# Finer first loads, six x buffers and 4 KB copy packets in an attention and feed-forward layer

## The diff under test

The weights for V and K come in three parts (columns 0 to 511, 512 to 767, 768 to 1023), the last part first, with V and K units to match; x tiles 2 to 6 are issued behind the arrival of single parts. The x buffers number six, not three, from tile 14 on. The order of the vector work on the first three tiles changes, and ScalarE takes one square root ahead of the first. The part with columns 0 to 511 is issued after the ninth V operand, not the fourth. The 2 MB copy of x into the output waits for Wq's arrival. The 14 copies in HBM are cut into pieces of 4 KB read (2 KB written).

```diff
--- before.py
+++ after.py
@@ -46,7 +46,7 @@
 
 
 
-SLOT_OF = [i % 7 if i < 14 else (i - 14) % 3 for i in range(NKT)]
+SLOT_OF = [i % 7 if i < 14 else (i - 14) % 6 for i in range(NKT)]
 SLOT_NEXT = [next((j for j in range(i + 1, NKT) if SLOT_OF[j] == SLOT_OF[i]), None) for i in range(NKT)]
 SLOT_USE = [sum(SLOT_OF[j] == SLOT_OF[i] for j in range(i + 1)) for i in range(NKT)]
 
@@ -64,10 +64,19 @@
     return v_units(kt, 1) + (k_units(kt // 4, 1) if kt % 4 == 0 else [])
 
 
+def part(P):
+    return 0 if P < 4 else P // 2 - 1
+
 
 AFTER = [[] for _ in range(NKT)]
-for _i in range(2, NKT):
+for _i in range(6, NKT):
     AFTER[_i] = tile_units(33 - _i)
+for _t in range(4):
+    AFTER[_t + 1] = [("V", 31 - _t, 6, 8)]
+AFTER[4] = AFTER[4] + k_units(7, 1)[:2]
+AFTER[5] = [("V", 31, 4, 6), ("V", 30, 4, 6)]
+AFTER[6] = [("V", 29, 4, 6), ("V", 28, 4, 6)] + AFTER[6]
+AFTER[7] = AFTER[7] + k_units(7, 1)[2:]
 AFTER[31] = AFTER[31] + tile_units(1) + tile_units(0)
 for _m in range(9):
     AFTER[9 + _m] = AFTER[9 + _m] + v_units(31 - _m, 0) + {3: k_units(7, 0), 7: k_units(6, 0), 8: k_units(5, 0)}.get(_m, [])
@@ -231,7 +240,7 @@
     ws = sb("ws", [128, 64], F32, TAB_AT + 2848)
     idb = sb("idb", [128, 128], BF16, TAB_AT + 3104)
     st = sb("st", [128, 4, 16], F32, TAB_AT + 3360)
-    eps = sb("eps", [128, 1], F32, TAB_AT + 3616)
+    eps = sb("eps", [128, 2], F32, TAB_AT + 3616)
     xin = [sb(f"xin{i}", [128, 1024], F32, DYN_AT + 4096 * i if i < 3 else XIN_AT + 2048 + 4096 * (i - 3))
            for i in range(7)]
     xnb = [sb(f"xnb{i}", [128, 1024], BF16, DYN_AT + 12288 + 2048 * i if i < 2 else XIN_AT) for i in range(3)]
@@ -281,8 +290,8 @@
 
     l_cv = sem("l_cv")
     l_x = [sem(f"l_x{i}") for i in range(7)]
-    l_wv = [sem(f"l_wv{i}") for i in range(2)]
-    l_wk = [sem(f"l_wk{i}") for i in range(2)]
+    l_wv = [sem(f"l_wv{i}") for i in range(3)]
+    l_wk = [sem(f"l_wk{i}") for i in range(3)]
     l_wq, l_wo = sem("l_wq"), sem("l_wo")
     l_w12 = [sem(f"l_w12{i}") for i in range(NW12)]
     l_ho = [sem(f"l_ho{i}") for i in range(NHO)]
@@ -296,7 +305,7 @@
     l_q = {k: [sem(f"l_q{k}{i}") for i in range(2)] for k in QW}
     l_o = [[sem(f"l_o{hf}_{i}") for i in range(2)] for hf in range(2)]
 
-    s_idf, s_sel, s_idb = sem("s_idf"), sem("s_sel"), sem("s_idb")
+    s_eps, s_idf, s_sel, s_idb = sem("s_eps"), sem("s_idf"), sem("s_sel"), sem("s_idb")
     s_bn, s_ag, s_sd, s_rc, s_ap = sem("s_bn"), sem("s_ag"), sem("s_sd"), sem("s_rc"), sem("s_ap")
     s_tr, s_ev, s_xv, s_u, s_ue = sem("s_tr"), sem("s_ev"), sem("s_xv"), sem("s_u"), sem("s_ue")
     s_tab, s_ones = sem("s_tab"), sem("s_ones")
@@ -367,7 +376,9 @@
                     e.wait_ge(s_ue, n - 4)
                 if kind == "V":
                     kt, pa, pb = a, b, c
-                    e.wait_ge(l_wv[pa // 4], 16)
+                    e.wait_ge(l_wv[part(pa)], 16)
+                    if part(pa) != part(pb - 1):
+                        e.wait_ge(l_wv[part(pb - 1)], 16)
                     q = XV_OF[n]
                     e.wait_ge(s_xv, q + 1)
                     for d in range(8):
@@ -376,7 +387,7 @@
                 else:
                     P, cb = a, b
                     t0, t1 = max(4 * cb, PK0[P]), 4 * cb + 4
-                    e.wait_ge(l_wk[P // 4], 16)
+                    e.wait_ge(l_wk[part(P)], 16)
                     e.wait_ge(s_ev, 32 - 4 * cb)
                     o = bank[:, 0:(t1 - t0) * 128].rearrange("p (h m) -> p h m", h=2)
                     c0 = (t0 % 16) * 64
@@ -530,6 +541,8 @@
             e.wait_ge(s_ag, i + 1)
             e.activation(s[:, 14:15], s[:, 13:14], AF.Sqrt, bias=eps[:, 0:1], scale=1.0).then_inc(s_sd, 1)
 
+        e.wait_ge(s_eps, 1)
+        e.activation(eps[:, 1:2], eps[:, 0:1], AF.Sqrt, bias=0.0, scale=1.0)
         e.wait_ge(l_cv, 16)
         for i in range(3):
             deviation(i)
@@ -681,12 +694,13 @@
         def ones_at(k0, k1):
             return ones[:, VOFF[k0] // 130:VOFF[k1] // 130, :, :]
 
-        e.memset(eps[:, :], EPS)
+        e.memset(eps[:, 0:1], EPS).then_inc(s_eps, 1)
         e.memset(idf[:, :], 1.0).then_inc(s_idf, 1)
-        for i in range(3):
-            statistics(i)
-        for i in range(2):
-            normalise(i)
+        statistics(0)
+        statistics(1)
+        normalise(0)
+        statistics(2)
+        normalise(1)
         for i in range(NKT):
             if i + 2 < NKT:
                 normalise(i + 2)
@@ -912,11 +926,12 @@
         e.wait_ge(s_sel, 1)
         e.tensor_copy(idb[:, :], idf[:, :]).then_inc(s_idb, 1)
 
-        def load_kv_weights(hf):
-            c = slice(512 * hf, 512 * hf + 512)
-            e.dma_start(Wv[:, :, c], WD["Wv"][:, c].rearrange("(d p) j -> p d j", p=128)).then_inc(l_wv[hf], 16)
-            e.dma_start(Wk[:, :, c], WD["Wk"][:, c].rearrange("(d p) j -> p d j", p=128)).then_inc(l_wk[hf], 16)
-
+        def load_kv_weights(k):
+            c = (slice(0, 512), slice(512, 768), slice(768, 1024))[k]
+            e.dma_start(Wv[:, :, c], WD["Wv"][:, c].rearrange("(d p) j -> p d j", p=128)).then_inc(l_wv[k], 16)
+            e.dma_start(Wk[:, :, c], WD["Wk"][:, c].rearrange("(d p) j -> p d j", p=128)).then_inc(l_wk[k], 16)
+
+        load_kv_weights(2)
         load_kv_weights(1)
         for q, (n, kt) in enumerate(VUNITS):
             e.wait_ge(s_ev, 32 - kt)
@@ -924,9 +939,7 @@
                 e.wait_ge(s_u, VUNITS[q - 4][0] + 1)
             e.tensor_copy(XV[q % 4].rearrange("p d (h r) -> p d h r", h=2),
                           xn_at(kt).rearrange("p h d r -> p d h r")).then_inc(s_xv, 1)
-            if q == 3:
-                e.wait_ge(l_wv[1], 16)
-                e.wait_ge(l_wk[1], 16)
+            if q == 8:
                 load_kv_weights(0)
             if q - 4 >= 0 and VUNITS[q - 4][0] + 1 < OTHER_HALF_DONE <= VUNITS[q - 3][0] + 1:
                 e.wait_ge(s_u, OTHER_HALF_DONE)
@@ -952,6 +965,10 @@
             c = 16 * (int(k[1]) - 1)
             e.dma_start(QW[k][J % 2][:, :, :], slab[:, c:c + 16, :]).then_inc(l_q[k][J % 2], 16)
 
+        def copy_slab(to, of, s):
+            e.dma_start(to.rearrange("p (a c) n -> a p (c n)", a=4),
+                        of.rearrange("p (a c) n -> a p (c n)", a=4)).then_inc(s, 16)
+
         def after_fill(f):
             kind, k = FILL[f]
             j = k // 2
@@ -961,9 +978,9 @@
                     load_gated(j + NW12)
                 if j % 5 == 1 and j < 5 * 2 * NCAST:
                     c = j // 5
-                    e.dma_start(h1_d[c], h1sl[c % NCAST + 16 * (c // NCAST)]).then_inc(l_h1, 16)
+                    copy_slab(h1_d[c], h1sl[c % NCAST + 16 * (c // NCAST)], l_h1)
                 if j % 5 == 3 and j < 40:
-                    e.dma_start(w3_d[j // 5], w3sl[j // 5]).then_inc(l_w3[j // 5], 16)
+                    copy_slab(w3_d[j // 5], w3sl[j // 5], l_w3[j // 5])
             elif kind == "wo" and k >= 24:
                 if k == 24:
                     e.wait_ge(l_cp, 16 * 8)
@@ -1024,11 +1041,14 @@
             e.dma_start(xin[SLOT_OF[i]][:, :], xk[31 - i]).then_inc(l_x[SLOT_OF[i]], 16)
 
         e.dma_start(cv[:, :], cvec).then_inc(l_cv, 16)
-        for i in range(4):
-            load_x(i)
+        load_x(0)
+        load_x(1)
+        e.wait_ge(l_wv[2], 16)
+        load_x(2)
+        load_x(3)
+        e.wait_ge(l_wk[2], 16)
+        load_x(4)
         e.wait_ge(l_wv[1], 16)
-        load_x(4)
-        e.wait_ge(l_wk[1], 16)
         load_x(5)
         load_x(6)
         for i in range(NKT):
@@ -1039,6 +1059,7 @@
         def load_residual(w):
             e.dma_start(XA[w % NXA][:, :], xT[w % 8][:, w // 8 * 512:w // 8 * 512 + 512]).then_inc(l_xr[w % NXA], 16)
 
+        e.wait_ge(l_wq, 16)
         for fo in range(8):
             e.dma_start(out[fo][:, 1536:2048], xT[fo][:, 1536:2048]).then_inc(l_cp, 16)
         e.wait_ge(s_u, NU)
```

## The program it belongs to

```python
xn = layernorm(x)                      # x: (4, 4096, 1024) f32
# attention, 16 heads of 64, ALiBi bias
q, k, v = heads(xn @ Wq + bq), heads(xn @ Wk + bk), heads(xn @ Wv + bv)
p = softmax(q @ k.T / 8 + slope[h] * (key - query))
attn = (p @ v) @ Wo + bo
# feed-forward, 1024 -> 4096 -> 4096 -> 4096 -> 1024
h = silu((xn @ w1.T) * s1) * ((xn @ w2.T) * s2)
h = gelu((h @ h1.T) * sh1)
h = gelu((h @ h2.T) * sh2)
out = x + attn + (h @ w3.T) * s3
```

## The kernel as it stood

| what | value |
|---|---|
| median of 3 runs | 2820.66 us (2817.15 to 2825.74) |
| the profiled execution: time / span of its slowest core | 2843.19 us / 2841.6 us |
| spans of the 8 cores | 2810.3 to 2841.6 us |
| busy TensorE matmul / VectorE / ScalarE / GpSimd | 98% / 51% / 45% / 11% |
| chain that ended last | 93% TensorE, 2% DMA, 2% issue |
| packets under 8 KB, of 137515 | 136784 |
| one 512 KB x tile, issue to landing | 6.4 us |
| one copy of h1 / w3, issue to landing | 21.0 / 19.4 us |

### Profiler output for the unedited kernel

One profiled execution on the slowest core, in us unless ns is written; L12 is line 12 of the kernel. 1 busy time (PEld: TensorE's weight loads), 2 busy tenths in 40 slices (PEclk: granted clock), 3 DMA queues, 4 the chain that ended last, 5 costly groups with the idle time before them and its releaser, 6 DMA issues.

```text
span 2841.6 us, 58955 instructions; the slowest of 8 cores (2810.3 to 2841.6 us)
## 1 busy us (share of the span) xinstructions
PE 2776.6 (98%) x20516; PEld 1658.0 (58%) x20516; DVE 1444.9 (51%) x2666; ACT 1291.4 (45%) x2312; POOL 316.8 (11%) x531
## 2 busy tenths in 40 slices
PE   6999999989999999999999999999999999999999
PEld 3544444434444446666666666666666666666666
DVE  5522222222232356666666666656656656666664
ACT  4528878869889843233223223323323223333231
POOL 3310000000000011111111011111110011111101
PEclk9999999999999999999999999999999999999999
DMA  8537899896644478777777787777778977777765
GB/s 187 145 71 108 99 90 123 107 91 111 95 73 99 90 146 152 122 132 132 122 132 132 216 157 132 124 130 131 126 129 203 174 130 133 126 133 134 124 138 106
DMA packets 137515, 362.53 MB, mean 128 GB/s; under 512 B 31184, under 2 KB 53840, under 8 KB 136784
## 3 DMA queue, kind: packets, MB, share of 16 engines
q0 software_dynamic: 73728, 255.88, 59.9%
q1 hardware_dynamic: 61200, 91.72, 12.3%
q10 hardware_dynamic: 2304, 11.17, 1.3%
HBM read 564.24 MB, written 50.33 MB: 216 GB/s over the span
## 4 chain that ended last, share of the span: by engine, by line
PE 93%; DMA 2%; issue 2%; ACT 1%; DVE 1%; POOL 0%; another core or an unknown queue 0%; DVEq 0%; POOLq 0%; ACTq 0%; SPq 0%
PE PS L524 61%; PE PS L425 16%; PE PS L440 5%; PE PS L456 4%; PE PS L403 2%; PE PS L422 2%; PE PS L384 1%; PE PS L374 1%; DMA Wk<-Wk 1%; DMA xin<-xk 1%; ACT eT L594 1%; DMA W<-h_d 1%; ACT Q L583 0%; PE PS L465 0%; DVE st L666 0%
## 5 line engine op out<-in xcount | busy, mean ns | idle before, releaser
L613 ACT ACTIVATE ROW<-ROW,cv 128x342 f32<-128x342 f32 (+1 forms) x384 | 222.8, 580 | 950.8 <-DVE ROW L825 950.8
L594 ACT ACTIVATE eT<-PS,p 128x512 bf16<-128x512 f32 x972 | 593.3, 695 | 117.0 <-PE PS L440 111.1
L425 PE MATMUL PS<-XN,W 128*128 128x512 bf16 x2048 | 570.2, 385 | 10.3 <-issue 7.1
L524 PE MATMUL PS<-Bh,W 128*128 128x342 bf16 (+1 forms) x2688 | 402.9, 308 | 0.0
L524 PE MATMUL PS<-Ah,W 128*128 128x342 bf16 (+1 forms) x2496 | 374.2, 308 | 0.0
L524 PEld LDWEIGHTS PS<-Bh,W 128*128 128x128 bf16 x2688 | 261.2, 97 | 132.0
L524 PEld LDWEIGHTS PS<-Ah,W 128*128 128x128 bf16 x2496 | 242.7, 97 | 122.5
L732 DVE SCALAR_TENSOR_TENSOR TH<-TH,PS 128x512 f32<-128x512 f32 x128 | 87.9, 687 | 412.1 <-ACT TH L574 408.3
L524 PE MATMUL PS<-Bt,X 128*128 128x342 bf16 (+1 forms) x1792 | 280.1, 308 | 1.3 <-DVE X L811 1.3
L524 PE MATMUL PS<-Bt,W 128*128 128x342 bf16 (+1 forms) x1792 | 280.1, 308 | 0.0
L456 PEld LDWEIGHTS PS<-V,eT 128*128 128x128 bf16 x3888 | 191.8, 98 | 142.9 <-issue 20.1
(11 more groups left out here) (91 smaller groups left out, 2462.0 us busy)
## 6 DMA issues: line engine op xcount, KB each, us to landing
W<-h2sl POOLq DMA_DIRECT2D x192, 512.0 KB, 7.1
W<-h1sl POOLq DMA_DIRECT2D x156, 512.0 KB, 7.2
W<-w POOLq DMA_DIRECT2D x64, 512.0 KB, 8.7
W<-w_d SPq DMA_DIRECT2D x48, 512.0 KB, 6.8
xin<-xk SPq DMA_DIRECT2D x32, 512.0 KB, 6.4
W<-h_d SPq DMA_DIRECT2D x24, 512.0 KB, 8.8
w_d<-w3sl POOLq DMA_DIRECT2D x8, 1024.0 KB, 19.4
h_d<-h1sl POOLq DMA_DIRECT2D x6, 1024.0 KB, 21.0
```

Source lines behind the costliest of these rows:

```text
L425: t = e.matmul(bank, W12[j % NW12][:, 0 if kind == "w1" else 1, i, :], own(i, tc), start=(i == 0), stop=(i == 7))
L524: m = e.matmul(bank[:, 0:n], W[r][:, c, :], ops[PRODUCTS[r]][:, c, 0:n], start=(c == 0), stop=(c == 15))
L594: e.activation(eT[(n + k) % 8][:, :], BK[RING[M_OF[n + k] % 4]], AF.Exp, bias=p2[:, h * 32 + kt:h * 32 + kt + 1], scale=0.125).then_inc(s_ ...
L613: e.activation(R_[:, 0:n], R_[:, 0:n], AF.Gelu, bias=0.0, scale=cv[:, c0:c0 + 1]).then_inc(s_ac, 1)
```

## Timing with the edit

About level: a run takes 0.16% less time than it did.

| | before | after |
|---|---|---|
| median of 20 runs | 2825.52 us | 2819.61 us |
| ratio after / before, 95% interval | | 0.9984 (0.9976 to 0.9992) |
| the profiled execution: time / span of its slowest core | 2843.19 / 2841.6 us | 2821.52 / 2819.6 us |
| V units begin, mean of 8 cores | 19.0 us | 24.4 us |
| Q units begin, mean of 8 cores | 163.9 us | 159.2 us |

The kernel became 4.5 us faster (0.0016 of 2824), not 17.6.

What follows compares the result with a forecast made beforehand. TensorE was taken to bound the kernel nearly everywhere, so only its idle time could be won: 2820.7 - 9.5 (start and x buffers) - 8 (attention) = 2803 us, range 2786 to 2818.

Steps and rivals of the forecast that it cites:

- the 5 us gap before the fourth x tile: In the first 60 us: TensorE's idle gap would be mostly closed and the first transpose come about 3 us sooner, together 7 us.
- the 9.5 us by which start and buffers were to bring the Q units forward: Before attention: 7 us from the first 60 us plus 2.5 us from six x buffers, shifting all that follows.
- some 14 us of idle time stays: In the first 60 us: of TensorE's 21.8 us idle, about 14 us would remain because the same bytes must come.
- Six buffers were to return 2.5 us: From 120 to 140 us: TensorE idles 2.8 us for x tiles with three buffers; six would return about 2.5 us.
- Shorter pieces were to halve the issue waits: In attention, 216 to 1000 us: shorter copy packets would halve TensorE's 17.9 us of issue waits, about 9 us, taken as 8.
- the other side: Strongest case for slower: slower copies delay gated weights and x tiles, losing 15 us more than the start wins; 2826 us, chance 0.04.
- Four times the packets: Copies in HBM, in the case for slower: four times the packets slow the copies on DMA engines already 0.92 busy.
- "Issue" as instructions that arrive late behind long packets: In attention: TensorE's 17.9 us of issue waits, up to 4.4 us each, read as instructions late behind the copies' long packets.

## Looking back

### Why the forecast of 2803 us was wrong

The main cause of the measured 4.5 us is the six x buffers, helped by the shorter copy pieces; the new three-part start, which was to bring 7 us, brings none and takes part of that back. Six buffers (with the copy of x behind Wq), the start and the long pieces left as they were, gave a ratio of 0.9976 to the kernel before (0.9960 to 0.9992); short pieces alone 0.9984 (0.9963 to 1.0004); both together, with the old start, 0.9975 and 0.9979 in two sets, 6 to 7 us. With the new start as well it is 0.9984 and 0.9990. By the mean span of the 8 cores the new start costs 4.5 us on the same chip (2814.9 against 2810.4). The two gains do not add up in full.

- **The start was to close the 5 us gap before the fourth x tile and bring the first transpose 3 us sooner: 7 us.** This step failed. Of the 9.5 us by which start and buffers were to bring the Q units forward, 4.7 came, and the buffers alone account for 4.2 to 4.4. The first transpose did come sooner, at 11.7 us where it had come at 13.9 (means of 8 cores). But the V units begin at 24.4 us in place of 19.0. The third x tile is issued only when the first part of Wv has landed (13 us on the slowest core) and arrives at about 20 us, where it had been in place at 11; VectorE has its statistics ahead of the second tile's normalisation in its program, and TensorE stands 10.3 us. I read the order of the loads from the diff, not the order of the instructions that wait for them.
- **Was that hold the loss?** No. With the third and fourth tiles issued at once the V units began at 15.9 us, yet Q began at 160.1 us, not sooner than 159.2. An 11.6 us hole opened behind them instead, while the DMA engines were 1.00 and 1.13 busy. With the old order of loads and the other parts of the change, Q begins at 159.0 us. So three orders of the loads lead to the same end of the first stage within 1.1 us: each moved the idle time and none removed it. By 60 us each kernel has moved 12.9 to 13.3 MB a core. This fits a start that is bound by the bytes of weights and x; no run moved fewer bytes, so it is argued and not shown.
- **"The same bytes still have to come, so some 14 us of idle time stays."** Too little: 27.2 us of the first 60 are idle after, 21.8 before (slowest cores; means 26.2 and 22.4). The clock gave part of that back. From 30 to 40 us three of the four later cores before were granted a clock of 0.50 to 0.52 (1.2 GHz) and the fourth 0.75; after, the same four have 1.00, as these two rows of core 0, before and after, show. My estimate of what the lower clock costs in the first 60 us (busy time of each window times the missing share of the clock, mean of 8 cores) is 2.9 us before and 0.4 after.

```profile
30.00:40.00 10.00, 7.63 (x30) 3.66 (x32) 6.04 (x13) 4.16 (x8) 4.65 (x5) 0.50 0.97 280
```

```profile
30.00:40.00 10.00, 8.09 (x66) 5.72 (x67) 6.50 (x14) 5.66 (x11) 6.28 (x7) 1.00 0.98 325
```

- **Six buffers were to return 2.5 us.** Right in kind, small in size. TensorE was busy 36.1 of the 40 us from 120 to 160, mean of 8 cores, and is busy 39.6 with six; Q begins 4.2 to 4.4 us sooner (163.9 to 159.7 with long pieces, 163.4 to 159.0 with short ones). In both pairs the copy of x was put behind Wq as well. In the kernel before that wait would be over before the copy's turn comes (Wq lands at 135.3 to 143.1 us, the copy is issued at 138.6 to 144.8), so the gain needs the buffers; whether six buffers would keep it without the wait was not tried. I had read 20 us of one core, 2.8 us of idle time; that core idles 3.5 us in the 40 us, and the mean of the cores is 3.9.
- **Shorter pieces were to halve the issue waits and bring 8 us.** The waits did fall, to about half or less: 10.0, 6.8 and 6.7 us a core in the three kernels with long pieces, 0.5 to 3.8 us in the six profiles with short ones. The time fell by only 3.4 us with that edit alone (2823.8 to 2820.4, ratio 0.9984, 0.9963 to 1.0004). Two things were mis-sized. The rows came from the worst core of an execution 22.5 us above the median: from 216 to 1060 us it stood 21.2 us in issue where the mean of the cores is 10.0 us. And the pieces have a price that stood only in the case for the other side: on the slowest cores copies land after 37 to 51 us instead of 15 to 21 (medians), a w1/w2 tile issued from 216 to 760 us takes 19 to 31 us to land, where it took 9 to 13 before (medians of the cores), and TensorE waits 0.4 to 4.3 us a core for such tiles, up to 12.1 us at once. With long pieces that wait is 0.0 in every profile.
- **"Four times the packets", and 2826 us for the other side.** Both figures are wrong. The traces have each copy as 32 packets of 32 KB written before and 512 of 2 KB after, sixteen times as many; 448 packets of 32 KB are gone and 7168 of 2 KB have come, with some 21500 of 4 bytes. And 15 us more lost than the start wins would be 2836 us; 2826 us is the start's 9.5 us won and 15 us lost.
- **"Issue" as instructions that arrive late behind long packets.** Supported, though not proved. The waits fall when the pieces are shorter and nothing else is changed (10.0 to 2.1 us a core). A 32 KB packet of a copy holds a DMA engine for 3.4 to 4.9 us (means of the cores), a 2 KB packet for 0.2 us. The profile lists an instruction queue (q8): 175 packets, 2.87 MB before, so 16 KB each. In the profiles of the three kernels with long pieces TensorE has 67 waits called issue of over 1 us from 216 to 1060 us, all cores; 48 of them end within 2.5 us after such a packet has landed, and a moment taken at random does so in 20% of cases. The profile does not say for which engine a packet is. The Trainium skill, "DMA: Bandwidth & Descriptors", section "Queues, rings and completion order", says that each DMA engine alternates between the queues that have work at the granularity of packets; by that rule a short piece gives way sooner to every other queue, and the copies' landing times, doubled here, agree with it. The tiles of w1 and w2 gain nothing from it: GpSimd issues them on the copies' own queue. The Trainium skill, "Runtime: NRT & Kernel Launch", section "Instruction fetch mechanics", says that each engine's sequencer fetches its program in blocks over a DMA queue of its own. The 16 KB packets of q8 agree with that.

What stays open: why the kernel with the new start ends later than the one with the old start, though Q begins within 0.2 us of it. In the profiles attention, from the last Q unit on, lasts 821.3 and 825.0 us with it and 815.8 and 819.0 without it, with 6.7 and 7.4 us of issue and w1/w2 waits a core against 2.1 and 4.0. But the variant with four tiles ahead has few such waits in its profile (1.1 us) and was no faster in the timed runs, and with long pieces the profiles show the reverse (820.9 us with the new start, 823.1 without). These waits differ from one execution to the next, and the slowest of 8 cores sets the time. The three parts of the start (weights, order on VectorE, later second half) were not tried one by one, and the copy of x behind Wq was never run apart from the six buffers. Why the gains of buffers and pieces do not add up is open too.

### What to carry to other kernels

When the DMA engines are busy all through a start, as here (shares of 0.94 to 1.03 in the first 40 us of the slowest cores), count the bytes that must land before the matrix engine has work for good; reordering them moved the hole here and did not close it, and every in-order engine that waits for a postponed tile holds its later work as well. More buffers where a load waits for a buffer pay what the gap was worth, and that gap is to be measured on all cores and to its end. Shorter pieces cut the unexplained waits here, but the copies took twice as long, and so did the loads behind them in the same queue; count the packets in a trace, and look at what has a deadline in that queue.

### What the runs showed of the hardware

- The two cores of a pair differ: before, Q begins at 161 to 162 us on one and 165 to 167 on the other, in all four pairs. Which core is the later one changes between kernels (of the first pair it is core 0 before, and core 1 with nothing but the short pieces added), and between executions of one kernel: with six buffers, short pieces and the old start, Q begins on cores 2 and 3 at 162.2 and 157.4 us in one profile and at 157.9 and 160.5 in the other. So a profile of one core can show either.
- A copy of 1 MB written in HBM lands after 15 to 21 us in long pieces and after 37 to 51 us in pieces of 4 KB read, at a DMA share of 0.92 before and 0.83 after on the slowest cores, and 0.84 in both by the mean of 8 cores (400 to 600 us). The engines were not fuller; the copy got less of them. A load of 512 KB behind such copies in the same queue took 9 to 13 us and then 19 to 31.
- On core 0 of the kernel before, TensorE stood 5.5 us until 30.9 us, and its clock was granted at 0.50 (1.2 GHz) from 30 to 40 us, with 7.63 of 10 us busy; the changed kernel, with holes of at most 1.7 us from 23 to 40 us, kept 1.00 there, though it had stood 10.1 us until 22.05 us.
- Waits of TensorE for which the profile shows no releaser came beside long copies in HBM (up to 5.5 us at once) and tended to end just after a 16 KB packet of the instruction queue had landed: 48 of 67 within 2.5 us, 20% by chance.
